# Attention and FP4 feed-forward block: softmax sums inverted in compact form, with stage c0 two steps later

### What does this kernel compute?

```python
q, k, v = split_heads(x @ qkv_w.T + qkv_b)
q, k = rotate(q), rotate(k)
q = q / max(norm(q), 1e-12);  k = k / max(norm(k), 1e-12)
out = softmax((q @ k.T) * HD ** -0.5) @ v
x = layernorm(x + out @ out_w.T + out_b)
h = silu(fp4_linear(x, w_gate)) * fp4_linear(x, w_up)     # blocks of 16 quantised to FP4
x = layernorm(x + fp4_linear(h, w_down))
```

### What does the change do?

The sums are inverted once per head and query. In `post`, after the store, SyncE reads one of the 16 equal rows of sums of each of the four heads back as 128 partitions x 16 (`sums`); one step later (`sums`) VectorE inverts it and SyncE stores it in a new DRAM tensor `rS`. For a tile, `osum` is then read from `rS` with each row spread over 16 partitions, and `divide` only multiplies. Stage c0 and all behind it start two steps later. The lower bound under the squared norms moves from VectorE to GpSimd, into a tile of its own (`ssqc`).

```diff
-    LAG["c0"] = LAG["post"] + KB // QH - 1
+    LAG["sums"] = LAG["post"] + 1
+    LAG["c0"] = LAG["post"] + KB // QH + 1
...
+        def sums_rows(dram, a, rows_a_head, row):
+
+            head = ((a // KB) * H + (a % (H // GH)) * GH)
+            col = ((a // (H // GH)) % QH) * NQ
+            first = head * rows_a_head + row
+            return dram[first:first + (GH - 1) * rows_a_head + 1:rows_a_head, col:col + NQ]\
+                .rearrange("h (i n) -> h i n", n=GH * NQ // P)
...
-                    sp.wait_ge(d_osb, (t // (KB // QH)) * (16 * (KB // QH)) + 16 * (KB // QH))
+                    if t % (KB // QH) == 0:
+                        for i in range(2):
+                            sp.wait_ge(d_rsum[i], 16 * (KB // QH // 2) * (t // (KB // QH) + 1))
...
-                        sp.dma_start(osum[:, c, :], head[group, :, HD:2 * HD, :]).then_inc(d_oraw, 16)
+                        rows = rS[(t // KB) * H + c * PAIRS:(t // KB) * H + (c + 1) * PAIRS, None,
+                                  (t % KB) * P:(t % KB + 1) * P]
+                        sp.dma_start(osum[:, c, :], rows.broadcast_to([PAIRS, HD, P])).then_inc(d_oraw, 16)
                     wait(sp, "vec_c1", "y", t - 1)
                     sp.dma_start(xb[:], x[bass.ds(t * P, P), :]).then_inc(d_x, 16)
+                if "sums" in on_:
+                    a = u - LAG["sums"]
+                    wait(sp, "vec_sums", "recip", a)
+                    sp.dma_start(sums_rows(rS, a, 1, 0), sums[:, a % 2, :]).then_inc(d_rsum[a % 2], 16)
+                if "post" in on_:
+                    a = u - LAG["post"]
+                    sp.wait_ge(d_osb, 16 * (a + 1))
+                    if a >= 2:
+                        sp.wait_ge(d_rsum[a % 2], 16 * (a // 2))
+                    sp.dma_start(sums[:, a % 2, :], sums_rows(oS, a, 2 * HD, HD)).then_inc(d_sums[a % 2], 16)
...
-                        wait(dve, "vec_a1", "ssq", ta1)
-                        dve.tensor_scalar(ssq[:], ssq[:], 1e-24, None, ALU.max).then_inc(S["vec_a1"], 1)
...
+                def invert_sums():
+
+                    if "sums" in on_:
+                        a = u - LAG["sums"]
+                        dve.wait_ge(d_sums[a % 2], 16 * (a // 2 + 1))
+                        dve.reciprocal(sums[:, a % 2, :], sums[:, a % 2, :]).then_inc(S["vec_sums"], 1)
...
                         dve.wait_ge(d_oraw, 16 * N_ORAW * (tc0 + 1))
-                        dve.reciprocal(osum[:], osum[:]).then_inc(S["vec_c0"], 1)
-                        wait(dve, "vec_c0", "recip", tc0)
                         wait(dve, "pe_c1", "attn_out", tc0 - 1)
                         dve.tensor_tensor(onT[:], oraw[:], osum[:], ALU.mult).then_inc(S["vec_c0"], 1)
...
                     gated(0)
                     gated(1)
+                    invert_sums()
                     for k in range(3):
...
                     if "c2" not in on_:
                         normalise()
+                    invert_sums()
                     weight_tiles()
...
-                    wait(pool, "vec_a1", "clamp", ta1)
-                    pool.tensor_tensor(rnorm[:], ssq[:], mhalf[:].broadcast_to([P, 2 * H]), ALU.pow)\
+                    wait(pool, "vec_a1", "ssq", ta1)
+                    pool.tensor_scalar(ssqc[:], ssq[:], 1e-24, None, ALU.max).then_inc(S["pool_a1"], 1)
+                    wait(pool, "pool_a1", "clamp", ta1)
+                    pool.tensor_tensor(rnorm[:], ssqc[:], mhalf[:].broadcast_to([P, 2 * H]), ALU.pow)\
                         .then_inc(S["pool_a1"], 1)
```

More of the change, by code:

```diff
@@ L98, in attention_and_fp4_ffn @@
         ssq = sb("ssq", [P, 2 * H])
+        ssqc = sb("ssqc", [P, 2 * H])
         rnorm = sb("rnorm", [P, 2 * H])
@@ L113, in attention_and_fp4_ffn @@
         osum = sb("osum", [P, DC, P])
+        sums = sb("sums", [P, 2, GH * NQ // P])
         onT = sb("onT", [P, DC, P])
@@ L141, in attention_and_fp4_ffn @@
         BA, BC0, BC1 = bank
+        rS = nc.dram_tensor("inverse_sums", [TOKENS // SEQ * H, SEQ], F32).ap()
         oS = nc.dram_tensor("attn_outT", [TOKENS // SEQ * H * 2 * HD, SEQ], F32).ap()
@@ L169, in attention_and_fp4_ffn @@
             "vec_xs": ["lo"],
-            "vec_a1": ["qk", "v", "rot_s", "ssq", "clamp"],
+            "vec_a1": ["qk", "v", "rot_s", "ssq"],
             "vec_a2": ["norm", "kT"],
@@ L175, in attention_and_fp4_ffn @@
             "vec_h": ["lo_a", "lo_b"],
-            "vec_c0": ["recip", "onT"],
+            "vec_sums": ["recip"],
+            "vec_c0": ["onT"],
             "vec_c1": ["y", "stats", "aggr", "x1"] + [f"quant{i}" for i in range(9)],
@@ L179, in attention_and_fp4_ffn @@
             "vec_c3": ["y", "stats", "aggr", "out"],
-            "pool_a1": ["rot_c", "rot", "rnorm"],
+            "pool_a1": ["rot_c", "rot", "clamp", "rnorm"],
             "lo_a2": ["lo_q", "lo_k"],
@@ L208, in attention_and_fp4_ffn @@
         d_osb = sem("d_osb")
+        d_sums = [sem(f"d_sums{i}") for i in range(2)]
+        d_rsum = [sem(f"d_rsum{i}") for i in range(2)]
         d_out = sem("d_out")
```

### Where does the old version spend its time?

The page is one execution under the profiler, slowest core; times in us unless marked ns, Lnnn a source line. Parts: engine busy times, 40 slices in busy tenths (PEclk is TensorE's granted clock), DMA queues, the critical chain, the costliest instruction groups (busy, mean ns, idle before and its releaser), DMA issues.

```text
span 1828.4 us, 32081 instructions
## 1 busy us (share of the span) xinstructions
PE 1638.5 (90%) x11426; PEld 837.9 (46%) x11426; DVE 1499.6 (82%) x3031; ACT 1322.4 (72%) x1745; POOL 880.1 (48%) x824
## 2 busy tenths in 40 slices
PE   3468899999999999999999999999999999999745
PEld 2332244454444444454444444454444454444445
DVE  7875378888888888888888888888888887777786
ACT  2249987877788787877787787877787777777301
POOL 5665555545554555555554555555554551111121
PEclk7669999999999999999999999999999999999877
DMA  2000110111011111111011111111011101111100
GB/s 65 20 29 26 38 38 28 42 35 42 30 39 37 40 37 31 42 35 41 28 41 35 42 37 32 41 35 42 27 42 35 41 30 32 34 36 35 41 23 12
DMA packets 84958, 64.72 MB, mean 35 GB/s; under 512 B 8512, under 2 KB 75968, under 8 KB 84800
## 3 DMA queue, kind: packets, MB, share of 16 engines
q1 hardware_dynamic: 84800, 62.68, 11.0%
HBM read 37.49 MB, written 25.17 MB: 34 GB/s over the span
## 4 chain that ended last, share of the span: by engine, by line
DVE 34%; PE 32%; issue 14%; ACT 10%; POOL 8%; DVEq 1%; DMA 0%; SPq 0%; POOLq 0%; ACTq 0%
PE bank L375 16%; PE pv L361 8%; ACT prob L521 8%; PE scores L346 5%; DVE ex L626 4%; DVE am L620 4%; POOL rot_c L971 4%; DVE sc L621 3%; DVE xn L628 2%; POOL rnorm L980 2%; DVE qk L716 2%; DVE rot_s L735 2%; DVE ri L622 2%; DVE hqT_lo L832 2%; DVE h L823 2%
## 5 line engine op out<-in xcount | busy, mean ns | idle before, releaser
L521 ACT ACTIVATE prob<-scores 128x1024 f32<-128x1024 f32 x1024 | 990.9, 1027 | 184.0 <-PE scores L346 176.5
L361 PE MATMUL pv<-prob,vst 128*32 128x512 f32 x4096 | 546.4, 605 | 0.7
L980 POOL TENSOR_TENSOR rnorm<-ssq,mhalf 128x32 f32<-128x32 f32 x64 | 347.3, 5427 | 18.1 <-DVE ssq L743 17.7
L346 PE MATMUL scores<-qT,kT 64*128 64x512 f16 x2048 | 329.5, 384 | 27.6 <-ACT prob L521 22.8
L346 PEld LDWEIGHTS scores<-qT,kT 64*128 64x128 f16 x2048 | 67.5, 94 | 490.0 <-ACT prob L521 335.6
L971 POOL TENSOR_TENSOR rot_c<-rot_c,rot_s 128x512 f32<-128x512 f32 x64 | 86.8, 1357 | 215.3 <-DVE rot_s L735 215.3
L375 PE MATMUL bank<-wgu_hi,xqT_hi 128*128 128x352 f32 x464 | 161.9, 349 | 0.3 <-DVE xqT_lo L807 0.3
L967 POOL TENSOR_TENSOR rot_c<-qk,cosb 128x512 f32<-128x512 f32 x64 | 92.5, 1445 | 130.6 <-DVE qk L716 130.6
L375 PE MATMUL bank<-wgu_hi,xqT_lo 128*128 128x352 f32 x464 | 149.5, 322 | 0.0
L375 PE MATMUL bank<-wgu_lo,xqT_hi 128*128 128x352 f32 x464 | 149.4, 322 | 0.0
L232 POOL TENSOR_TENSOR qk<-qkn,qk 128x512 f16<-128x512 f32 x112 | 129.2, 1175 | 37.1 <-ACT qk L554 37.0
(11 more groups left out here) (131 smaller groups left out, 3219.8 us busy)
## 6 DMA issues: line engine op xcount, KB each, us to landing
attn_outT<-osb SPq DMA_DIRECT2D x64, 256.0 KB, 2.0
xT_s<-in_xT SPq DMA_DIRECT2D x64, 128.0 KB, 2.2
oraw<-attn_outT SPq DMA_DIRECT2D x128, 64.0 KB
osum<-attn_outT SPq DMA_DIRECT2D x128, 64.0 KB
xb<-in_x SPq DMA_DIRECT2D x64, 128.0 KB, 2.0
out<-y SPq DMA_DIRECT2D x64, 128.0 KB, 1.7
x<-in_gate_up_w SPq DMA_DIRECT2D x11, 128.0 KB, 2.0
prob<-in_qkv_wT SPq DMA_DIRECT2D x1, 768.0 KB, 4.7
```

The source lines that it names most:

```text
L346: last = pe.matmul(scores[:, p, ab, :], kT[rows, k_pair + p, j * P:(j + 1) * P], qT[rows, q_pair + p, :], start=True, stop=True, tile_posi ...
L361: last = pe.matmul(pv[r:r + 2 * HD, :], vst[:, j, hh, :], prob[:, j % 2, hh, :], start=j == 0, stop=j == KB - 1, tile_position=(0, r))
L521: act.activation(prob[:, j % 2, 2 * p:2 * p + 2, :], scores[:, p, :, :], ACT.Exp, scale=SM_SCALE).then_inc(S["act_exp"], 1)
L980: pool.tensor_tensor(rnorm[:], ssq[:], mhalf[:].broadcast_to([P, 2 * H]), ALU.pow)\
```

### How fast was the old version?

| | |
|---|---|
| time, median (3 runs) | 1830.54 us (1829.99 to 1831.14) |
| profiled execution: time, span | 1830.39 us, 1828.4 us |
| busy: PE, DVE, ACT, POOL | 1638.5, 1499.6, 1322.4, 880.1 us |
| chain that ended last, by engine | DVE 34%, PE 32%, issue 14%, ACT 10%, POOL 8% |
| inversion of osum (L766), 128x256 | 64 times, mean 1723 ns, no idle time before it |
| inverse roots on GpSimd (L980), 128x32 | 64 times, mean 5427 ns |

### What was expected?

The schedule was taken to lie on the path, with full steps chained through TensorE's products, exponentials and VectorE's quantisation. The delay's 24.6 us less 3 us at the end left about 21.5 us: 1,852 us, range 1,843 to 1,858 us.

### Faster or slower?

Slower: a run takes 1.3% more time than it did.

The changed kernel takes 1855.01 us (median; 1854.36 to 1855.59) against 1830.44 us: slower by 24.6 us, a ratio of 1.0132 (95% interval 1.0116 to 1.0148). The profiled execution has a span of 1852.7 us, 24.3 us more than before. Ratios are given as they were measured over the fast runs; the quotient of two medians can differ from them in the fourth decimal.

The account below looks back on a forecast made before the run.

Parts of the forecast that it names:

- The delay of two steps: Stage c0 two steps later: 2 x 19.30 + 2 x 18.76 - 2 x 25.77 = 24.6 us longer.
- The wide inversion: Inversion of osum on VectorE, 1,723 ns, 64 times: off the chain in full steps, so removing it buys close to nothing.
- The way to a faster kernel: TensorE's 0.42 us idle before a weight load, owed to the inversion: 24 us back, 1,828 us; chance of faster 0.06.
- 3 us were taken off: Steps at the end: inversion on the chain with 1.67 us in one shown; 0.5 us taken for each of six.
- The bound on GpSimd: GpSimd's clamp under the squared norms: finds room where its engine waits, with no time added.
- The new transfers: Added transfers of the sums: find room where their engines wait, with no time added.

### Why was the prediction right?

**Main cause.** The change made the kernel 24.6 us slower (1.0132, interval 1.0116 to 1.0148) because stage c0, which reads the attention result back, and all behind it start two steps later. The kernel before with only that one number changed took 24.2 us longer (1.0132, interval 1.0117 to 1.0147), and the whole change with c0 as early as before, and the compact inversion where VectorE waits anyway, took the time of the kernel before (1.0001, interval 0.9991 to 1.0010).

**The delay of two steps was said to cost 24.6 us in itself: right; with the delay alone it was 24.2 us.** A pipeline over a fixed number of items pays for a deeper lag with steps in which not all stages have work. Two full steps of 25.77 us became two with attention alone, at 19.30 us each, and two without attention came on top. In the prediction the latter had 18.76 us each; in the changed kernel they took 18.27 and 19.28 us in turn. The steps at both ends together cost far more than the full steps they replace, since a full step overlaps both kinds of work in 25.77 us. That the sum came out to half a microsecond is in part luck. In the profiled execution with the delay alone, the stretch behind the last store of the attention result grew by 35.5 us and not by 2 x 18.76 = 37.5 us, and the stretch of the 64 stores shrank by 11.8 us and not by 12.9 us; the two misses, -2.0 and +1.1 us, leave 0.9 us.

**The wide inversion was said to be no link of the chain in steps with attention: right.** VectorE was busy for 90.3 us less and full steps stayed at 25.77 us. With the inversion left out altogether the kernel took 0.9996 of its time (0.9987 to 1.0005). VectorE's share of busy time, 82%, was no sign of what the inversion was worth: it ran while TensorE worked off the gate and up products that the chain went through. In the kernel before, a row of the chain and a row of the timeline:

```profile
1013.46 2.12 PE bank L375 x12
```

```profile
1013.73 1.72 DVE L766 RECIPROCAL osum<-osum 128x256 f32<-128x256 f32 x1
```

The Trainium skill, Perfetto Trace Analysis, section Optimization Strategies, says that where TensorE idles for other engines, those that block the critical path are to be optimised; the case agrees, in that leaving out 110 us of inversions on VectorE away from that path moved the time by 0.6 us, within its uncertainty.

**The way to a faster kernel was that VectorE's gate product, right behind the inversion, released TensorE after 0.42 us of idling: it fell.** With the inversion left out the same weight load of TensorE still idled 0.42 us, with the product behind the gate product named as its releaser, and the step kept its length. Even in the kernel before, a load in the same place of an earlier round (at 1013.38 us) idled 0.42 us with no releaser named.

**At the end 3 us were taken off, 0.5 us for each of six steps, because the wide inversion stood on the chain there: this term was too large.** It is the one that was mis-sized. With the delay alone, which keeps the inversion, the stretch from the last store of the attention result to the end lasted 150.5 us, and in the whole change 150.5 us too. Over six of its steps, from the first norm at 1707.40 us to that at 1819.49 us, the kernel with the delay alone took 112.1 us; the changed one took 111.7 us: less than 0.1 us a step and not 0.5. Without the two later steps the missing inversion was worth more there, 115.0 us becoming 113.6 us with the inversion left out and 113.8 us with the compact one, one execution each; that is still half of the 3 us at most. The other terms partly cancelled. By the profiled executions the changed kernel is 3.0 us longer than the forecast for the missing inversion, 0.9 us for the start of attention, which came later, and 0.8 us for single longer steps, and 2.0 us shorter because the two added steps lengthened the end by 35.5 us and not by 37.5 us; that leaves 2.7 us of the 3.0 us between 1,852 us and 1855.01 us.

The reason at the end is TensorE's clock. In these steps TensorE idles while VectorE quantises, and its clock falls to the lower of its two levels; the clock is the number behind POOL's:

```profile
1762.00:1764.00 2.00, 0.00 (x0) 0.00 (x0) 1.62 (x7) 0.00 (x0) 0.80 (x2) 1.00 0.02 7
1766.00:1768.00 2.00, 0.00 (x0) 0.00 (x0) 2.00 (x5) 0.00 (x0) 0.28 (x1) 0.50 0.00 0
```

It is still low when the gate and up products begin, and it rises somewhere within them. The windows of the changed kernel over two such bursts, each cut at the rise of the clock or just behind it:

```profile
1753.60:1755.40 1.80, 1.80 (x9) 1.80 (x8) 1.11 (x3) 0.87 (x2) 0.00 (x0) 0.53 0.23 77
1755.40:1762.00 6.60, 6.13 (x42) 5.82 (x40) 5.06 (x13) 0.93 (x2) 0.54 (x1) 1.00 0.21 61
1771.90:1775.80 3.90, 3.90 (x15) 3.90 (x15) 1.88 (x4) 1.34 (x3) 0.00 (x0) 0.50 0.16 50
1775.80:1780.00 4.20, 4.20 (x30) 4.09 (x29) 3.02 (x7) 0.47 (x1) 0.00 (x0) 1.00 0.16 47
```

At 0.50, which is 1.2 GHz, a product of 352 columns took 0.49 us, at 1.00, which is 2.4 GHz, 0.32 us. Where the clock rose after 1.7 us (a mean of 0.53 over 1.80 us) the 18 products held the chain for 3.52 us, where it rose after 3.9 us for 4.53 us. The two kinds of step take turns. Where the clock rose early, the inversion had been the longer branch, and taking it away gave 0.5 us (18.77 us in the kernel with the delay alone, 18.27 us in the changed one). Where it rose late, the products were the longer branch already with the inversion there, at 4.08 to 4.23 us; without it they took 4.53 us, because the clock rose later still, and the step grew by 0.3 to 0.4 us (18.89 and 18.98 to 19.28 us). So most of what one step gained the next one gave back. That the earlier end of the step before is what shifted the rise fits the rows, and no run separates it. The Trainium skill, TensorE: Matmul & The Clock Gate, section What's actually happening, has the same two levels, 1.2 and 2.4 GHz, and says that the point of the rise varies by 500 ns either way; the trace agrees with the levels (0.50 and 1.00), and the rise varied by more than that (1.7 and 3.9 us into a burst).

**The bound on GpSimd was said to find room where its engine waits: right in the full steps, not at the start.** Before attention begins each step waits for GpSimd's inverse roots, and 0.19 us more in each (12.14 to 12.33 us) made the first store 0.9 us later. Moving the bound alone showed the same 0.9 us in the trace. The size is not firm: with the whole change, c0 as early as before and the compact inversion ahead of the sine product, the first store came only 0.3 us later.

**The new transfers were said to be hidden: right.** Small packets (under 512 bytes) rose from 8,512 to 25,408, and a full step stayed at 25.77 us. With these transfers and no delay the kernel took the time of the kernel before (1.0001).

### What carries over to other kernels?

In a software pipeline, price one more step of lag before anything else: it costs the step with only the early stages, plus the step with only the late ones, minus one full step, here 19.30 + 18.8 - 25.77 = 12.3 us for each, against 24.2 us measured for two. Work taken off a busy engine is worth what the chain of waits says at that place, and that a wait names a releaser does not mean that an earlier release would shorten it. If a small result must be ready before a later stage, look first for a place for it within the same step before adding a step of lag: 0.25 us of work at a spot where its engine waits anyway cost nothing that could be measured, and at a spot on the chain the same instruction cost 5.0 us over the run (4.4 us by the length of the full steps).

### What did the runs show of the hardware?

TensorE's clock rose at 1.7 us into one burst and at 3.9 us into the next of the same kernel, though the bursts held the same instructions and came 19.3 and 18.3 us after the one before; the late rise made the step 1.0 us longer, 19.28 against 18.27 us. Taking away VectorE's 1.7 us beside such bursts shortened every other step by 0.5 us and lengthened the ones between by 0.3 to 0.4 us.

The inversion of 128x256 elements took 1.72 us and of 128x16 elements 0.24 us (means of 64), so most of its time went with the elements of a partition: (1.72 - 0.24) / 240 = 6.2 ns for each element, an estimate from these two sizes, which leaves 0.14 us fixed. An addition or a product of the same 128x256 elements took 0.42 us.
